# Expert products from rounded parts in ten steps instead of four

### Which function is being tuned?

```python
def _expert_ffn(x, w1, wg, w2):
    return jax.nn.silu(x @ w1) * (x @ wg) @ w2
output = _expert_ffn(x, Ws1, Wsg, Ws2)
...
for e in range(NUM_ROUTED):
    w_e = jnp.sum(topk_probas * (topk_idxs == e), axis=-1)
    output = output + _expert_ffn(x, W1[e], Wg[e], W2[e]) * w_e[..., None]
```

### What does the change do?

Gate and up are made from rounded parts in steps 4 to 13 instead of 10 to 13. Steps 4 to 7 need the first half's tokens in two parts, which are placed in the second slot of `qrep`, the buffer of the cell's query stacks. ScalarE rounds those tokens once they are transposed, in the weave of steps 0 to 2, and GpSimd subtracts ahead of the preparation of the gate weights. Each further split step has one rounded copy on ScalarE and one subtraction on GpSimd, both placed in the step before it.

```diff
-SPLIT_STEPS = range(10, 14)
+SPLIT_STEPS = range(4, 14)
...
-    rest = [..., st("clamp", 22, 23) + st("route_weigh", 0)]
+    rest = [..., st("clamp", 22, 23) + st("route_weigh", 0) + st("x_split", 0)]
...
-        x_high = tok_r[:, TH:NT, :].rearrange("p i d -> p (i d)").rearrange("p (c t) -> p c t", c=KC)
-        x_low = nc.alloc_sbuf_tensor_at("x_low", [P, KC, HALF], F32R, offset=place["parts"] + 2 * 3 * HALF * 2)
+        x_high = [nc.alloc_sbuf_tensor_at("x_high0", [P, KC, HALF], F32R, offset=place["qrep"] + 8 * HALF * 2),
+                  tok_r[:, TH:NT, :].rearrange("p i d -> p (i d)").rearrange("p (c t) -> p c t", c=KC)]
+        x_low = [nc.alloc_sbuf_tensor_at("x_low0", [P, KC, HALF], F32R, offset=place["qrep"] + 8 * HALF * 2 + KC * HALF * 4),
+                 nc.alloc_sbuf_tensor_at("x_low1", [P, KC, HALF], F32R, offset=place["parts"] + 2 * 3 * HALF * 2)]
...
+            gp.wait_ge(s["x_high_ready"], 1)
+            gp.tensor_tensor(x_low[0][:, :, :], xnT[:, :, 0:HALF], x_high[0][:, :, :].bitcast(F32),
+                             ALU.subtract).then_inc(s["x_low_ready"], 1)
+
+            def x_split(n):
+
+                if n == 0:
+                    return
+                gp.wait_ge(s["x_high_ready"], 2)
                 gp.wait_ge(s["ck_stored"], 16 * 4)
-                gp.tensor_tensor(x_low[:, :, :], xnT[:, :, HALF:2 * HALF], x_high.bitcast(F32),
+                gp.tensor_tensor(x_low[1][:, :, :], xnT[:, :, HALF:2 * HALF], x_high[1].bitcast(F32),
                                  ALU.subtract).then_inc(s["x_low_ready"], 1)
...
-                        terms = [(high, x_high[:, kk, :]), (high, x_low[:, kk, :]), (low, x_high[:, kk, :])]
+                        terms = [(high, x_high[n][:, kk, :]), (high, x_low[n][:, kk, :]), (low, x_high[n][:, kk, :])]
...
-                    pe.wait_ge(s["x_low_ready"], 1)
+                    pe.wait_ge(s["x_low_ready"], k // (NE + 1) + 1)
...
-                act.activation(x_high, xnT[:, :, HALF * n:HALF * n + HALF], ACT.Copy).then_inc(s["x_high_ready"], 1)
+                act.activation(x_high[n][:, :, :], xnT[:, :, HALF * n:HALF * n + HALF], ACT.Copy).then_inc(s["x_high_ready"], 1)
```

More of the change, by code:

```diff
@@ L159, in step_order @@
     plan += st("ln_out", 2) + st("score", 22, 23) + st("clamp", 16, 17, 18, 19) + st("xt", 0) + st("route", 0)
-    rest = [st("values", 4) + st("clamp", 20, 21) + st("values_copy", 4) + st("route_rank", 0), st("clamp", 22, 23) + st("route_weigh", 0)]
+    rest = [st("values", 4) + st("clamp", 20, 21) + st("values_copy", 4) + st("route_rank", 0), st("clamp", 22, 23) + st("route_weigh", 0) + st("x_split", 0)]
     def expert(k, mx=None):
@@ L669, in _ @@
                 gp.dma_start(part_dram[1, u].rearrange("a p t -> p a t"), parts[:, u, :, :]).then_inc(s["ck_stored"], 16)
-            def x_split(_):
-                gp.wait_ge(s["x_high_ready"], 1)
+            gp.wait_ge(s["x_high_ready"], 1)
[5 more added lines that the diff above has]
+                gp.wait_ge(s["x_high_ready"], 2)
                 gp.wait_ge(s["ck_stored"], 16 * 4)
-                gp.tensor_tensor(x_low[:, :, :], xnT[:, :, HALF:2 * HALF], x_high.bitcast(F32),
+                gp.tensor_tensor(x_low[1][:, :, :], xnT[:, :, HALF:2 * HALF], x_high[1].bitcast(F32),
                                  ALU.subtract).then_inc(s["x_low_ready"], 1)
```

### What does the profiler show before the change?

One profiled execution on the slowest core, in us unless ns is written; L12 is line 12 of the kernel. 1 busy time (PEld: TensorE's weight loads), 2 busy tenths in 40 slices (PEclk: granted clock), 3 DMA queues, 4 the chain that ended last, 5 costly groups with the idle time before them and its releaser, 6 DMA issues. The chain is left out here.

```text
span 453.7 us, 6884 instructions
## 1 busy us (share of the span) xinstructions
PE 402.9 (89%) x2410; PEld 251.1 (55%) x2416; DVE 337.7 (74%) x841; ACT 156.3 (34%) x235; POOL 139.1 (31%) x160
## 2 busy tenths in 40 slices
PE   7899879999999997999986999999878789867784
PEld 3476447745556555666554677775444357643343
DVE  4488328478545999859999768678895955699896
ACT  3466524423322111232263334332116343440331
POOL 4009900018700631524462642231212121011230
PEclk9999999589999998999999999999999969989899
DMA  8820000003212033222798940692000860000001
GB/s 275 251 68 1 7 4 1 2 0 117 93 48 71 0 93 92 94 92 94 166 212 130 158 148 3 99 170 34 1 0 30 134 94 3 1 1 4 20 14 58
DMA packets 33714, 32.69 MB, mean 72 GB/s; under 512 B 3876, under 2 KB 32784, under 8 KB 33680
## 3 DMA queue, kind: packets, MB, share of 16 engines
q1 hardware_dynamic: 31088, 28.99, 28.9%
q0 software_dynamic: 992, 1.68, 1.2%
q10 hardware_dynamic: 1600, 1.57, 1.1%
HBM read 28.04 MB, written 4.19 MB: 71 GB/s over the span
## 5 line engine op out<-in xcount | busy, mean ns | idle before, releaser
L920 PE MATMUL bank<-xnT,wexp 128*128 128x512 f32 x192 | 90.2, 608 | 0.0
L946 PE MATMUL bank<-wexp,wT 128*128 128x256 f32 x192 | 51.6, 393 | 5.2 <-DVE x L1537 5.2
L920 PEld LDWEIGHTS bank<-xnT,wexp 128*128 128x128 f32 x192 | 36.1, 194 | 36.2 <-issue 33.3
L1209 ACT ACTIVATE silu_sb<-bank 128x512 f32<-128x512 f32 x32 | 19.1, 597 | 86.9 <-PE bank L920 86.8
L1404 DVE TENSOR_SCALAR probs<-probs,hi 128x512 f32<-128x512 f32 x64 | 33.8, 580 | 15.9 <-ACT probs L1159 15.7
L946 PEld LDWEIGHTS bank<-wexp,wT 128*128 128x128 f32 x192 | 35.6, 194 | 15.7 <-issue 11.5
L608 POOL TENSOR_TENSOR mx_grid<-parts,bl 128x1024 bf16<-128x1024 fp8e4 x9 | 17.2, 1908 | 86.1 <-DVE parts L1736 86.1
L1159 ACT ACTIVATE probs<-bank 128x1024 f32<-128x1024 f32 x32 | 32.3, 1026 | 32.2 <-PE bank L832 32.2
L593 POOL TENSOR_TENSOR mxraw<-mxraw,mx_grid 128x512 f32<-128x512 f32 x12 | 15.3, 1272 | 79.9 <-DVE mx_grid L1571 79.9
L832 PE MATMUL bank<-qrep,krep 32*128 32x256 f32 x256 | 36.7, 424 | 1.8 <-issue 1.0
L832 PEld LDWEIGHTS bank<-qrep,krep 32*128 32x128 f32 x256 | 25.4, 200 | 13.6 <-issue 11.8
(11 more groups left out here) (276 smaller groups left out, 800.1 us busy)
## 6 DMA issues: line engine op xcount, KB each, us to landing
wexp<-in_L_ffn_W SPq DMA_DIRECT2D x28, 256.0 KB, 4.5
krep<-part_dram SPq DMA_DIRECT2D x32, 128.0 KB, 6.1
qrep<-part_dram SPq DMA_DIRECT2D x32, 128.0 KB, 4.9
wexp<-in_L_ffn_Wg SPq DMA_DIRECT2D x14, 256.0 KB, 4.4
part_dram<-parts POOLq DMA_DIRECT2D x4, 384.0 KB, 3.0
part_dram<-parts SPq DMA_DIRECT2D x4, 384.0 KB, 5.3
x<-in_x ACTq DMA_DIRECT2D x2, 512.0 KB, 7.3
ctx<-in_ctx SPq DMA_DIRECT2D x2, 512.0 KB, 7.1
```

The lines of the kernel that those rows point to most:

```text
L920: mm = pe.matmul(bank[:, bk, :], lhs, rhs, start=(kk == 0 and q == 0), stop=(kk == KC - 1 and q == len(terms) - 1))
L946: mm = pe.matmul(bank[:, 2 + pair, D * t:D * t + D], hid[k % 2][m][:, col:col + P], wexp[:, k % WR, 2, m, :], start=(m == 0), stop=(m == 1))
L1209: act.activation(silu_sb[:, w % 2, :], bank[:, 0, :], ACT.Silu if direct else ACT.Tanh, scale=1.0 if direct else 0.5).then_inc(s["sigmoid_ ...
```

### What were the times without the change?

| what | value |
| --- | --- |
| median of 3 runs | 455.76 us (453.59 to 456.38) |
| span of the profiled execution | 453.7 us |
| TensorE, matmul | busy 402.9 us (89%) |
| VectorE | busy 337.7 us (74%) |
| ScalarE | busy 156.3 us (34%) |
| GpSimd | busy 139.1 us (31%) |
| plain gate and up products (L920) | 192 records of 96 products, 90.2 us busy |
| one rounded copy on ScalarE (L1170) | 1,048 ns |
| one subtraction on GpSimd (L709) | 2,376 ns |
| VectorE's L1302, start of an inverse root, at 178.05 us | 0.17 us |

### Did it help?

Run time went up by 2.6%.

The changed kernel took 465.69 us (464.75 to 467.31) against 455.12 us before (453.59 to 456.38): slower, ratio 1.0261 with a 95% interval of 1.0211 to 1.0311. The profiled execution has a span of 465.6 us, 11.9 us more than before.

What follows compares the result with a forecast made beforehand. TensorE, close to full between about 142 and 231 us, was taken to set most of the pace, with VectorE nearly as full. 455.8 - 5.5 (shorter products) + 2.8 (VectorE held by GpSimd) = 453.1 us, range 448.5 to 457.5.

Steps and rivals of the forecast that it cites:

- What bounds the steps: Steps 4 to 9, about 142 to 231 us: TensorE close to full and setting most of the pace, VectorE nearly as full.
- The price of one subtraction: Each of six new GpSimd subtractions of 2.36 us costs VectorE about 1.4 us, 8.4 us in all.
- A third of it on the limiting chain: About a third of the 8.4 us VectorE loses lands where VectorE is the limit, taking back about 2.8 us.
- The idle time of VectorE in step 7: VectorE's idle time in step 7 was a reason to count only about a third of its 8.4 us loss.
- The gain of 5.5 us from steps 6 to 9: Less TensorE work in steps 6 to 9, 8 x 0.69 = 5.5 us at most; nothing counted for steps 4 and 5.
- The product itself: Gate and up in steps 4 to 9: rounded products save 0.69 us a pair, 8.3 us of TensorE work over twelve pairs.
- Copies, buffers and stacks: Six copies on ScalarE, which has room; buffers and query stacks add no visible wait, stacks being loaded after step 7.
- The way to the slower side: Subtractions hold VectorE's limiting chain nearly every time, TensorE's saving becomes waiting: adds 3.4 us, 459 us; slower by over 1% 0.10.
- a saving of 5 us: In the slower case, 5.0 us set against 8.4 us of VectorE blocking, leaving 3.4 us added.

### Why was the prediction wrong?

The forecast was 453.1 us, the measurement 465.69 us. The main cause is GpSimd's subtraction of the rounded weights, of which the change has ten instead of four: in five cases of the six new ones VectorE's next operation with two SBUF inputs stood still for about 2.1 us, on the chain that TensorE waits for. With those subtractions cut to one column in 128 and all else as in the change the kernel took 452.84 us, ratio 0.9978 (0.9935 to 1.0021) to the kernel before; with plain products and the subtractions kept it took 464.23 us, ratio 1.0216 (1.0129 to 1.0302).

**What bounds the steps: right for the kernel before, not for the changed one.** TensorE and VectorE were said to be nearly full together, with TensorE setting most of the pace. Once the subtractions held VectorE, it set the pace: at step 9, with TensorE waiting for it 2.20 and 2.55 us, the kernel was 9.04 us late with the shorter products and 9.04 us late with the plain ones.

**The price of one subtraction: too low.** It was put at 1.4 us, from one small operation that took 1.56 us instead of 0.17 us. That operation began 0.83 us after the subtraction (220.62 against 219.79 us), behind others that read PSUM. The price is what is left of the subtraction when an operation with two SBUF inputs comes up, here 2.06 to 2.21 us of 2.4, together 10.6 us instead of 8.4. VectorE's busy time rose by 10.8 us.

**A third of it on the limiting chain: this is the step that failed most.** 2.8 us was counted. The subtractions alone, under plain products, made the kernel 10.4 us late at step 11, about the 10.6 us for which they held VectorE in the change. They come at a fixed place in each step and met the quantisation, the inverse root, the residual and the routing weights, which stand in VectorE's queue ahead of the operation that frees TensorE's next bank. The idle time of VectorE in step 7 made up for none of it: under plain products the kernel was 6.23 us late at step 6 and 6.23 us late at step 8. In the change TensorE also ran at the lower clock behind waits of 2.99 and 4.63 us, with products 0.43 us apart instead of 0.23; behind the second of these places it did so in the kernel before too, after 3.04 us.

**The gain of 5.5 us from steps 6 to 9: also too high.** The product itself was priced right: 0.23 us apart in the change as before, so 8.3 us less in six steps. Without the six new subtractions 3.75 us of it showed at step 9, but 0.26 us at step 12. Of this, 2.5 us went at step 10, where the subtraction that the kernel before has too now fell on an operation just ahead of one that TensorE waits for, and 1.1 us at step 11, behind a wait of 2.85 us with the lower clock. With no large subtraction in any of the ten steps, in one execution, the lead went to a wait of 6.36 us for the query stacks. In the change itself, against the kernel with plain products and the same subtractions, 2.9 us of the gain was there at step 8, nothing at step 9 and 0.1 us at step 11. The 3.0 us between these two at step 12 come with a wait for the query stacks (1.44 against 0.50 us) and the lower clock around it, in steps whose products are the same in both, and whether the change has a part in them isn't shown.

**Copies, buffers and stacks: right.** Ten rounded copies of weights on ScalarE and the new place of the tokens are in the kernel that took 452.84 us. That the buffers add no wait before step 4 can be read from the change's own trace: the 1.35 us by which it is late at step 3 had built up before ScalarE's copy of the tokens ran, and the subtraction of the tokens, at 122.52 us, added nothing to it.

**The way to the slower side** was named, with the right mechanism, at 459 us and with a chance of 0.10, and lay outside the range given (448.5 to 457.5). Both its terms were off: 8.4 us of blocking instead of 10.6, and a saving of 5 us set against it of which 0.1 us was left at step 11.

In sum, from the traces: 10.44 us for the subtractions, less 0.13 us for the products, is the 10.31 us of step 11. 0.74 us came back by step 12 (9.57), 1.35 us was there before the changed steps, and the remaining 1 us of the 11.9 us between the spans comes behind the start of step 15 and wasn't traced further.

### What carries over to other kernels?

Before work goes to GpSimd because it is idle, lay its timeline beside VectorE's: a GpSimd operation on SBUF cost VectorE its remaining length whenever VectorE's next operation had two SBUF inputs, and in some rows also when it was a small tensor_scalar or a copy within SBUF, so a short stay on VectorE (1.22 us) can be cheaper than a long one on GpSimd (2.38 us). Place such an operation where VectorE reads PSUM or reduces, as at 192.76 us, where it cost next to nothing. A shorter matmul in a stage shared with a nearly full VectorE should be counted at the end of the stage, where the next wait may have taken it all.

### What did the hardware show that was not expected?

- The blocking doesn't depend on the size of the operation that is held: operations of 4, 28 and 512 columns all took 2.2 to 2.8 us beside a 2.4 us subtraction. TensorE's products beside the subtraction at 206.35 us kept their 0.23 us.
- The same wait doesn't always bring the lower clock: behind 3.31 us (kernel before, at 239.72 us) products ran 0.23 us apart, behind 2.85 us (subtractions of steps 4 to 9 cut, at 238.36 us) 0.43 us. Why is left open.
- 5 us of lead or lag can arise ahead of the changed steps: in 80 to 90 us the granted clock was 0.50 in the change and 0.83 in the kernel with all ten subtractions cut, which is the same program up to there.
- A copy on VectorE within SBUF is held too: six small bf16 copies took 3.88 us beside a subtraction and 1.85 us without it.
